# Joining the second graph product and the thirty update steps of a two-layer graph network in one block

**Trace summary.** One profiled execution on the slowest core, in us unless ns is written; L12 is line 12 of the kernel. 1 busy time (PEld: TensorE's weight loads), 2 busy tenths in 40 slices (PEclk: granted clock), 3 DMA queues, 4 the chain that ended last, 5 costly groups with the idle time before them and its releaser, 6 DMA issues. The chain is left out here.

```text
span 1941.0 us, 41693 instructions
## 1 busy us (share of the span) xinstructions
PE 1790.1 (92%) x12628; PEld 1683.5 (87%) x12628; DVE 1619.5 (83%) x4235; ACT 1327.9 (68%) x2651; POOL 964.0 (50%) x1703
## 2 busy tenths in 40 slices
PE   5789999739999999869999979999999999999997
PEld 4578999739999999857888869999999999999997
DVE  5799877639999999748665559999999999999996
ACT  4334555326666666444555459999999999999995
POOL 2000145535555555440101127777777777777774
PEclk9999999859999999979999999999999999999999
DMA  8776779147888888443656400000000000000002
GB/s 295 245 257 196 220 197 203 59 145 229 238 230 228 233 236 236 115 166 118 196 171 203 136 12 2 2 2 2 2 2 2 2 2 2 2 2 2 2 2 72
DMA packets 97235, 226.26 MB, mean 117 GB/s; under 512 B 20897, under 2 KB 51363, under 8 KB 88620
## 3 DMA queue, kind: packets, MB, share of 16 engines
q1 hardware_dynamic: 82476, 206.33, 34.1%
q0 software_dynamic: 14592, 17.91, 4.8%
HBM read 204.43 MB, written 19.75 MB: 115 GB/s over the span
## 5 line engine op out<-in xcount | busy, mean ns | idle before, releaser
L2036 PE MATMUL ffn_psH<-ffn_w2h,ffn_vTh 128*128 128x256 f32 x1320 | 391.8, 297 | 1.5 <-DVE ffn_u L2092 1.5
L2036 PE MATMUL ffn_psH<-ffn_w2h,ffn_vTl 128*128 128x256 f32 x1320 | 373.2, 283 | 0.0
L2036 PE MATMUL ffn_psH<-ffn_w2l,ffn_vTh 128*128 128x256 f32 x1320 | 372.8, 282 | 0.0
L2125 POOL TENSOR_SCALAR ffn_vn<-ffn_vn,ffn_rstd,ffn_shift 128x256 f32<-128x256 f32 x540 | 299.8, 560 | 21.1 <-issue 1.2
L2080 DVE BATCH_NORM_STATS2 ffn_stats<-ffn_vn 128x6 f32<-128x256 f32 x780 | 285.2, 408 | 25.1 <-ACT ffn_vn L2062 24.0
L2092 DVE SCALAR_TENSOR_TENSOR ffn_u<-ffn_th,ffn_psH 128x512 f32<-128x512 f32 x390 | 264.3, 678 | 7.3 <-ACT ffn_th L2059 7.3
L2036 PEld LDWEIGHTS ffn_psH<-ffn_w2h,ffn_vTh 128*128 128x128 f32 x1320 | 252.1, 191 | 2.5 <-DVE ffn_u L2092 1.7
L2036 PEld LDWEIGHTS ffn_psH<-ffn_w2l,ffn_vTh 128*128 128x128 f32 x1320 | 252.4, 191 | 0.8
L2036 PEld LDWEIGHTS ffn_psH<-ffn_w2h,ffn_vTl 128*128 128x128 f32 x1320 | 251.7, 191 | 0.0
L2062 ACT ACTIVATE ffn_vn<-ffn_u 128x512 f32<-128x512 f32 x390 | 248.6, 637 | 0.8 <-DVE ffn_u L2092 0.8
L2059 ACT ACTIVATE ffn_th<-ffn_psH 128x512 f32<-128x512 f32 x390 | 232.8, 597 | 1.6 <-PE ffn_psH L1999 1.6
(11 more groups left out here) (242 smaller groups left out, 4992.1 us busy)
## 6 DMA issues: line engine op xcount, KB each, us to landing
g_raw<-in_adjt SPq DMA_DIRECT2D x168, 384.0 KB, 4.6
g_raw<-in_wide SPq DMA_DIRECT2D x78, 512.0 KB, 4.3
moe_w1raw<-in_wall SPq DMA_DIRECT2D x33, 1024.0 KB, 5.2
moe_w2raw<-in_wall SPq DMA_DIRECT2D x33, 1024.0 KB, 5.9
moe_b<-in_eb SPq DMA_DIRECT2D x33, 128.0 KB
g_raw<-in_adjl SPq DMA_DIRECT2D x14, 256.0 KB, 2.7
g_raw<-in_narrow SPq DMA_DIRECT2D x13, 256.0 KB, 2.7
xn_rows<-rt_hn SPq DMA_DIRECT2D x8, 384.0 KB, 4.4
```

What stands on the lines that cost most here:

```text
L2036: last = pe.matmul(psH[w % R][:, q * D:(q + 1) * D], a[:, w % R, q * KD + k, :], b[:, k, :], start=(k == 0 and j == 0), stop=(k == KD - 1 ...
L2125: last = pool.tensor_scalar(vn[:, t, :], vn[:, t, :], rstd[:, s:s + 1], shift[:, s:s + 1], ALU.mult, ALU.add)
```

**Starting point.**

| what | value |
|---|---|
| median of 3 runs | 1944.17 us (1943.8 to 1944.34) |
| the profiled execution | 1942.8 us, its span 1941.0 us |
| granted TensorE clock, mean of the span | 0.973 of full speed |
| PE / DVE / ACT / POOL busy | 92% / 83% / 68% / 50% |
| chain that ended last | PE 28%, DVE 5%, POOL 3%, issue 3%, ACT 2% (it is followed back only to the steps block's start) |
| first graph block | 0 to about 400 us |
| experts and standardising | to about 879 us |
| second product | 879.5 to 1134.1 us |
| steps block | 1141.6 us to the end |

**Task.**

```python
# layer 0
x = x + relu(A_norm @ (layernorm(x) @ W.T))        # A_norm = d^-1/2 (adj + I) d^-1/2
x = x + mixture_of_experts(layernorm(x))           # 8 experts, top 2
# layer 1
s = layernorm(x) @ W1.T + b1
s = (s - mean(s, axis=0)) / (std(s, axis=0, ddof=1) + 1e-6)
x = x + A_norm1 @ s                                # the second product
h = layernorm(x)
for _ in range(30):                                # the thirty steps
    h = h + 0.01 * tanh(h)
    h = h * sigmoid(h)
    h = layernorm(h) * lw + lb
    h = h @ W.T + b
x = x + h
```

**Patch.**

1. `support` has two result buffers: `psS[0]` as before, `psS[1]` in the free half of the PSUM bank of `psD`. The support steps are spaced evenly (13 in q = 0, 14 in q = 1, all done at i = 10), panel 0's column sum is taken at i = 0, its fold and its `degrees` at i = 1. PE's `degrees(0)` waits for 14 copied support tiles, and odd support tiles from 14 on wait until DVE has read the degrees.
2. The second product and the steps are one block. The steps (class `Steps`) have no barrier before them and no slots with identity products: slot 13 is the turn after the last product. Their PSUM banks and their `vT`, `vTh`, `vTl`, `th`, `u` are lent by the product's accumulators, `raw`, `hi` and `lo`.
3. A panel p < 6 that has left the product makes its first update at once, on whole panels (1024 elements a partition): tanh behind `normalise` at 17, SiLU at 21, scale and shift at 26 on ACT; update at 17, statistics at 20, aggregate at 21 on DVE; four more small POOL instructions. `evict(p)` also waits for the SiLU of panel p - 1, since the update is kept in `out_t`.
4. The last panel is taken out at slots 0 to 11 of the steps: evict at 0 (ahead of the slot's own work), turn back at 2, add at 3, statistics at 4, normalise and tanh at 6, update at 7, SiLU at 8, statistics at 9, scale and shift at 11.
5. Pairs of items are now counted from the first chained item, 13, so item pairs are (13, 14), (15, 16), where they were (0, 1), (2, 3), ... (12, 13), (14, 15).

The diff, cut (the class `Steps` is `steps_block` with the lines shown changed; its instructions and their order in a slot are the same):

```diff
-        psS = psR[:, 0:D]
+        psS = (psR[:, 0:D], psT[:, PT - 1, D:2 * D])
...
         def support_steps(q, i):
             if q == 0:
-                return [i] if i < 8 else [2 * i - 8, 2 * i - 7]
-            return [18 + i] if q == 1 and i < 10 else []
+                return [i]
+            if q == 1 and i < 11:
+                return [CHUNKS + 2 * i, CHUNKS + 2 * i + 1] if i < 4 else [CHUNKS + 4 + i]
+            return []
+        AHEAD_OF_DEGREES = CHUNKS + 1
...
-                    if i == 1 and q >= 1:
+                    if i == (0 if q == 1 else 1) and q >= 1:
                         column_sum(q - 1)
...
-                        if i == 2:
+                        if i == (1 if q == 1 else 2):
                             fold(q - 1)
...
-                if t >= 1:
-                    pe.wait_ge(sup_done, t)
+                if t >= 2:
+                    pe.wait_ge(sup_done, t - 1)
+                if t % 2 and t >= AHEAD_OF_DEGREES:
+                    pe.wait_ge(deg_added, 1)
...
             def degrees(q):
                 pe.wait_ge(folded, q + 1)
+                if q == 0:
+                    pe.wait_ge(sup_done, AHEAD_OF_DEGREES)
...
-                    if i == 3 and q >= 1:
+                    if i == (1 if q == 1 else 3) and q >= 1:
                         degrees(q - 1)
...
+class Steps:
...
+        def closes(m, lag):
+            return chained(m, lag) and ((m - lag - G) % 2 == 1 or m - lag == ALL - 1)
...
+        def tensor(pe, m):
+            if G <= m < END and (m - G) % 2 == 0:
+                for w in (m, m + 1):
+                    gr = w % G
+                    if w < 2 * G:
+                        pe.wait_ge(ready, gr * Q // panels[1] + 1)
...
+                    elif w % R == 3:
+                        pe.wait_ge(x_done, panels[0] - 1)
+                    else:
+                        pe.wait_ge(evicted, panels[0] - (w % R != 0))
...
+        banks = ([acc[0][:, 0], acc[1][:, 0], acc[1][:, 1], psT[:, 2:4].rearrange("p q n -> p (q n)")],
+                 [psT[:, 0:2].rearrange("p q n -> p (q n)"), psM[:], psV[:], acc[0][:, 1]])
...
+        SLOTS_FROM = TURNS + 1
+        END = SLOTS_FROM + steps.end - steps.first
...
             def evict(p):
                     act.wait_ge(tr_done, p)
+                    act.wait_ge(v1_done, p)
...
+            def tanh(p):
+                tiles = tiles_of(p)
+                act.wait_ge(h_done, p + 1)
+                act.activation(update[:, 0:len(tiles) * D], z[...], ACT.Tanh).then_inc(th1_done, 1)
+            def silu(p):
+                act.wait_ge(u1_done, p + 1)
+                act.activation(z[...], update[:, 0:len(tiles) * D], ACT.Silu).then_inc(v1_done, 1)
+            def make_ready(p):
+                act.wait_ge(shift1_done, p + 1)
+                for i, t in enumerate(tiles_of(p)):
+                    last = act.activation(z[:, t, :], z[:, t, :], ACT.Identity, scale=rstd1[:, i:i + 1],
+                                          bias=shift1[:, i:i + 1])
+                last.then_inc(ready, 1)
...
                 if ended(m, 17) is not None:
                     normalise(ended(m, 17))
+                    tanh(ended(m, 17))
+                if ended(m, 21) is not None:
+                    silu(ended(m, 21))
+                if ended(m, 26) is not None:
+                    make_ready(ended(m, 26))
+                if last_panel(m, 0):
+                    evict(PANELS - 1)
...
+                if slot_of(m) is not None:
+                    steps.scalar(act, slot_of(m))
...
-def steps_block(nc, g, ffn, h0, out):
...
-            def slot(n, m, rounds):
-                if m < G:
-                    if m >= R:
-                        pe.wait_ge(u_done, n - R + 1)
-                    for q in range(Q):
-                        last = pe.matmul(psH[m % R][:, q * D:(q + 1) * D], g.ident[:], h0[:, m * Q + q, :],
-                                         start=True, stop=True)
-                    last.then_inc(mm_done, 1)
-                    return
...
-            act.activation(warm[:], w2[:, 0, 0:1], ACT.Silu)
```

More of the change, by code:

```diff
@@ L451, in copy_support @@
                 act.wait_ge(xmm_done, t + 1)
-                act.activation(s_row[:, t, :], psS, ACT.Copy).then_inc(sup_done, 1)
+                act.activation(s_row[:, t, :], psS[t % 2], ACT.Copy).then_inc(sup_done, 1)
             def column_sum(q):
@@ L1207, in second_graph_block @@
+def second_graph_block(nc, g, x_rows, w1, b1, wide, narrow, z, weights, ffn, out):
     with ExitStack() as ctx:
@@ L1226, in second_graph_block @@
         shift = sb("g1_shift", [P, WT])
+        stats1 = sb("g1_stats1", [P, WT, 6])
+        mv1 = sb("g1_mv1", [P, WT, 2])
+        veps1 = sb("g1_veps1", [P, WT])
+        rstd1 = sb("g1_rstd1", [P, WT])
+        mr1 = sb("g1_mr1", [P, WT])
+        shift1 = sb("g1_shift1", [P, WT])
+        update = out_t[:].rearrange("p k n -> p (k n)")
         half = sb("g1_half", [P, KD])
@@ L1260, in second_graph_block, with rounds @@
         w_loaded, wlw_done, lbm_done, delta_done = sem("w_loaded"), sem("wlw"), sem("lbm"), sem("delta")
-        w2_done, w2h_done = sem("w2"), sem("w2h")
+        w2_done, w2h_done, w2l_done = sem("w2"), sem("w2h"), sem("w2l")
+        th1_done, u1_done, v1_done, st1_done, aggr1_done = sem("th1"), sem("u1"), sem("v1"), sem("st1"), sem("aggr1")
+        eps1_done, rstd1_done, mr1_done, shift1_done, ready = (sem(n) for n in ("eps1", "rstd1", "mr1", "shift1", "ready"))
+        def rounds(t):
+            return t.rearrange("p a (b n) -> p (a b) n", n=2 * D)
+        banks = ([acc[0][:, 0], acc[1][:, 0], acc[1][:, 1], psT[:, 2:4].rearrange("p q n -> p (q n)")],
+                 [psT[:, 0:2].rearrange("p q n -> p (q n)"), psM[:], psV[:], acc[0][:, 1]])
+        banks = ([b.rearrange("p (c n) -> p c n", n=P) for b in banks[0]], banks[1])
+        lent = [rounds(t).rearrange("p r (c n) -> p r c n", n=P) for t in (raw[:, 4:6], hi[:, 0:4], lo[:, 0:4])]
+        lent += [rounds(raw[:, 0:2]), rounds(raw[:, 2:4])]
+        steps = Steps(sb, sem, g, ffn, z, out, banks, lent, (PANELS, WT),
+                      (evicted, x_done, ready, w2_done, w2l_done, var_done))
         def tiles_of(p):
@@ L1280, in ended, with slot_of, last_panel @@
             p = (m - after) // NT - 1
-            return p if (m - after) % NT == 0 and 1 <= p < PANELS else None
+            return p if (m - after) % NT == 0 and 1 <= p < PANELS - 1 else None
+        SLOTS_FROM = TURNS + 1
+        END = SLOTS_FROM + steps.end - steps.first
+        def slot_of(m):
+            return m - SLOTS_FROM + steps.first if m >= SLOTS_FROM else None
+        def last_panel(m, at):
+            return m == SLOTS_FROM + at
         def item(m):
@@ L1303, in _ @@
                     sp.dma_start(bias[:], b_in).then_inc(w_loaded, 16)
+            steps.sync(sp)
         @block.scalar
@@ L1347, in _ @@
                     normalise(ended(m, 17))
+                    tanh(ended(m, 17))
[5 more added lines that the diff above has]
+                    evict(PANELS - 1)
+                if last_panel(m, 6):
+                    normalise(PANELS - 1)
+                    tanh(PANELS - 1)
+                if last_panel(m, 8):
+                    silu(PANELS - 1)
+                if last_panel(m, 11):
+                    make_ready(PANELS - 1)
+                if slot_of(m) is not None:
+                    steps.scalar(act, slot_of(m))
                 if m == 2 * NT + 4:
@@ L1396, in aggregate, with first_update, first_statistics, first_aggregate @@
                 last.then_inc(aggr_done, 1)
+            def first_update(p):
+                tiles = tiles_of(p)
+                dve.wait_ge(th1_done, p + 1)
+                dve.scalar_tensor_tensor(out=update[:, 0:len(tiles) * D], in0=update[:, 0:len(tiles) * D], scalar=0.01,
+                                         in1=z[:, tiles[0]:tiles[-1] + 1, :].rearrange("p t d -> p (t d)"),
+                                         op0=ALU.mult, op1=ALU.add).then_inc(u1_done, 1)
+            def first_statistics(p):
+                dve.wait_ge(v1_done, p + 1)
+                if p >= 1:
+                    dve.wait_ge(aggr1_done, p)
+                for i, t in enumerate(tiles_of(p)):
+                    last = dve.bn_stats(stats1[:, i, :], z[:, t, :])
+                last.then_inc(st1_done, 1)
+            def first_aggregate(p):
+                if p >= 1:
+                    dve.wait_ge(shift1_done, p)
+                dve.wait_ge(st1_done, p + 1)
+                for i in range(len(tiles_of(p))):
+                    last = dve.bn_aggr(mv1[:, i, :], stats1[:, i, :])
+                last.then_inc(aggr1_done, 1)
             def variance():
@@ L1466, in _ @@
                     aggregate(ended(m, 10))
+                if ended(m, 17) is not None:
+                    first_update(ended(m, 17))
+                if ended(m, 20) is not None:
+                    first_statistics(ended(m, 20))
```

(19 more changed lines are left out.)

396 lines of the change are left out of this document (199 added, 197 removed).

**Effect.** Change in run time: -1.5%.

The median of four runs is 1915.02 us (1912.36 to 1918.21) against 1943.99 (four runs, 1940.29 to 1944.34): 0.9854 of the time, 95% interval 0.9841 to 0.9867, so 29.0 us less. The forecast was 1908.4, between 1900 and 1921. The sign, the range and the term of the border held; the terms of the pairs, of support and of the last panel's way out did not. The time is near that of the rival "pairs change nothing", 1915.4, and that is in part luck, since this rival still counts 5 us for support and 1.5 for the way out.

A forecast was written before the change was run, and what follows sets the result against it. It took PE and DVE as full in the steps, with a hole and slow start before them. Border -25.3, way out +1.5, pairs -7, support -5 make -35.8 us from 1942.8: 1907.0, as median 1908.4, range 1900 to 1921.

The forecast's parts named there:

- the border: Between second product and steps: joining them brings item 16's plain product from 1170.0 to 1144.7 us, 25.3 us less.
- the pairs: POOL's new pairing in the steps: tiles ahead of the power, PE waits less; 7 us less, bounds 0 and -12.
- support: Sweep 1, two result buffers: 1.2 us a tile instead of 1.67, DVE's low parts start 5 us earlier.
- the last panel's way out: Slots 16 to 24 of the steps: its ACT and DVE work in queues with little slack adds 1.5 us (0 to 6.6).
- pairs change nothing: Rival, steps: the waits come from the loop's length, not from the power; 1915.4 us, chance 0.24.
- the cover: Wide panels of the second product: eight splits in flight hide the new ACT and DVE work, over 10 us.
- The next aggregate ends at 1538.21 + 0.25, so veps would be at 1538.65: Pairs, POOL in the steps: tiles would then run from 1538.95 to 1540.05, one microsecond earlier.
- The bound of the waiting: Steps: PE's waiting, about 0.8 us in 26 slots, 12 us in all, the most the pairs could gain.
- It stays: Support's 5 us lead lasts, since DVE is nearly full behind it and PE is full later.
- 6 x 5.4 less 28.8: Slower rival: 5.4 us a panel on six, uncovered, turns 28.8 us of gain into over 0.2% loss; chance 0.04.
- the bound of support: Sweep 1: at most 11 us gained, from 26 tiles at 0.42 us each with no stall of ACT.
- The clock rival: Border: PE's clock falls in the 2 us lull between transposes and first product, losing 3.5 us; 1912, chance 0.04.

The follow-up runs named there:

- e2: Changed kernel with its support part undone, the joined block and new pairs staying; 1916.6 us, ratio 0.9867.
- e6: Changed kernel with POOL's scale and shift of the tiles moved ahead of the veps of the same slot; 1891.0 us, ratio 0.9736.
- e7: Changed kernel with POOL's power in the steps replaced by a subtraction, so the norm's scale is another number; 1898.3 us, ratio 0.9778.
- e11: Changed kernel with tanh, SiLU and statistics done twice in panels 0 to 4, the second time into unused tiles; 1916.5 us, ratio 0.9864.
- e3: Changed kernel with panel 0's sum at chunk 2 instead of 0, fold and degrees at chunk 3, degrees behind the 18th support tile; 1906.1 us, ratio 0.9815.
- e10: Changed kernel with POOL's tiles ahead of the veps and the pairing of the kernel before; 1893.8 us, ratio 0.975.

**Why the prediction was right, and where it was not.**

**The border, -25.3 us: right, -24.3.** From the first product of the second graph product to the first plain product of the steps it is 266.1 us, 290.4 before. (The 26.6 us between 1170.0 and 1143.4 hold 2.3 that this execution was ahead when the stage began.) In e2, with the first block of before, it is 265.0 us, 25.4 less. The steps came out nearly one by one. PE lost 1.01 us in the narrow panel (0.7 + 0.4 were expected), at the place named:

```profile
1128.23 0.39 PE L1851 MATMUL g_acc<-g_hi,g_sh 128*128 128x256 f32 x1 [1.01 <-DVE g_lo L1659]
...
1125.52 1.06 ACT L1593 ACTIVATE g_out_t<-l_z 128x1024 f32<-128x1024 f32 x1
...
1126.62 1.23 DVE L1688 SCALAR_TENSOR_TENSOR g_out_t<-g_out_t,l_z 128x1024 f32<-128x1024 f32 x1 [2.77 <-ACT g_out_t L1593]
```

DVE stands 2.77 us before the update, which waits for the tanh, with the low part behind it. A tanh of 1024 elements takes 1.06 us (1.0 assumed). The first product was foreseen at 1138.3 and came at 1137.26, item 16's at 1144.7 and at 1143.38; counted from the start of the second product both came about 1 us later than foreseen. That comes of the second product, which is 2.8 us longer than before where 1.1 was foreseen. 1.01 us of it is the wait shown, 0.64 another wait for a low part, at a time when no panel had left the product, so that it isn't the new work's:

```profile
879.91 0.77 PE L1851 MATMUL g_acc<-g_hi,g_sh 128*128 128x512 f32 x1 [0.64 <-DVE g_lo L1659]
```

The rest I can't place; in the ten other profiles of the joined block the second product takes 255.2 to 256.1 us, 1.0 to 1.9 longer than before. The table load is still there, on ACT inside the product now (at 965.07, ahead of the first SiLU and not of the tanh), 1.28 us under the cover.

**The last panel's way out, +1.5 us: nothing.** From the first plain product to the last it takes 0.5 us less than before, and with the pairing of before (e5) 0.6 more. That the queues of slots 16 to 24 had the room is my reading; no run has this way out alone.

**The pairs, -7 us: wrong, 0 to -1.** The mechanism was half right (the tiles follow POOL's list, not only the loop, as e6 and e7 show), and the step that failed is "The next aggregate ends at 1538.21 + 0.25, so veps would be at 1538.65". That aggregate was an exception. The ones before it on DVE, from the trace of before:

```profile
1532.87 0.24 DVE L2098 BATCH_NORM_AGGREGATE ffn_mv<-ffn_stats 128x2 f32<-128x6 f32 x2
...
1534.85 0.24 DVE L2098 BATCH_NORM_AGGREGATE ffn_mv<-ffn_stats 128x2 f32<-128x6 f32 x2
...
1536.83 0.24 DVE L2098 BATCH_NORM_AGGREGATE ffn_mv<-ffn_stats 128x2 f32<-128x6 f32 x2
```

They are 1.98 us apart; the one at 1538.21 comes after 1.38, since its slot has no low part. In the new order the tiles are rid of all that stood between veps and them, two other tiles, the power and the multiplication (1537.57 to 1539.90, 2.33 us), but wait for the aggregate of one item later, and that takes back 1.98. With the usual distance the tiles would start at 1537.27 + 1.98 + 0.30 = 1539.55 instead of 1539.90: 0.35 us earlier, not 0.95. This is worked out from the trace; what the runs show is the total, 757.6 us with the old pairs and 756.5 with the new. A wait in the kernel after shows the new chain:

```profile
1544.55 0.24 DVE L1386 BATCH_NORM_AGGREGATE ffn_mv<-ffn_stats 128x2 f32<-128x6 f32 x2
...
1544.99 0.20 POOL L1397 TENSOR_SCALAR ffn_veps<-ffn_mv 128x4 f32<-128x4 f32 x1 [1.56 <-DVE ffn_mv L1386]
1545.29 1.11 POOL L1407 TENSOR_SCALAR l_z<-l_z,ffn_rstd,ffn_shift 128x256 f32<-128x256 f32 x2
...
1546.45 0.66 PE L1307 MATMUL g_acc<-ident,l_z 128*128 128x128 f32 x4 [0.35 <-POOL l_z L1407]
```

POOL stands 1.56 us for the aggregate with two tiles behind it whose scale has been known since the last slot, and PE waits for just these. A removed instruction was priced; the wait that stayed in front was not. The Trainium skill ("PSUM — Partial Sum Buffer", Engine vs sequencer instructions) says that these engines' queues are strict first in, first out; the trace agrees, and e6 is the price of it here, 21.5 us.

**The bound of the waiting, 12 us: too small.** It was worked out as 51.3 - 50.4 us in 26 slots, with 0.45 us for a plain item over a split one. But that 0.45 is the difference of two unlike times: the 1.89 us of the eight plain products run to the end of the last one, the 1.4 of a split item from start to start. Where PE waits for nothing, in e6, the starts are:

```profile
1506.53 0.60 PE L1307 MATMUL g_psT<-ident,l_z 128*128 128x128 f32 x4
...
1510.27 1.03 PE L1307 MATMUL g_acc<-ident,l_z 128*128 128x128 f32 x8
...
1512.57 1.89 PE L1335 MATMUL g_acc<-ffn_w,g_raw 128*128 128x256 f32 x8
1514.30 0.60 PE L1307 MATMUL g_psT<-ident,l_z 128*128 128x128 f32 x4
```

The plain item has its 1.89 us here too, without any wait, but the next instruction starts 1.73 us behind its start, where a split item takes 1.44 (1508.83 to 1510.27). From transposes to transposes it is 3.74 us without a plain item and 4.03 with one: 0.29 more. So 13 x 3.74 + 4 x 0.29 = 49.8 us, 1.5 under the 51.3, 22.5 us over 390 items, and e6 gave 21.5.

**Support, -5 us: wrong, 2.3 by the ratio of e1 (0.6 to 4.1).** The tiles do follow each other at 1.19 us, and ACT's wait was in the sum (4 us found, at most 5 allowed). What wasn't is what PE does behind it: 4.08 us without work, then half the clock. Where the clock stayed whole and x's second piece came as late as in the run before (e11), the last copy ends at 56.4 us, and the prediction's 57.2 was about right. Where it fell, in the kernel after, it ends at 60.0, though x came 1.9 us earlier. "It stays" is right in e3, where all of the 9.4 us at the first product arrive at the last, but not always: in e6, e7 and e11 the first product on lows stands 3.6 to 4.2 us earlier than in the profile of after and the last product of the first sweeps only 0.6 to 2.4 us. Their granted clock is 0.66 from 80 to 100 us, in that of after 0.83.

**The sum.** On the same chip as before, e2 (the change without support) has 25.3 us less and e1 (support alone) 2.3 less, together 27.6; the change has 29.0 (25.9 to 30.9 by the interval of its ratio). In the terms of the forecast that is about -25 at the border instead of -25.3, nothing instead of +1.5, about -1 at most instead of -7, about -2 instead of -5. The error of 6.6 us is that of the pairs and of support, and the range held because the border is most of the gain. Two slips in the working change nothing: 6 x 5.4 less 28.8 is 3.6 us and so just under the 0.2%, and the 0.42 us a tile in the bound of support should be 1.67 - 1.225, near 0.445, which makes the bound 11.6. I had given "pairs nothing" 0.24 and should have given it more: that POOL had idle time ahead of the veps was listed as speaking for it, and it was the cause.

**The clock rival** (1912, the clock falling in the short lull at the border) didn't come: 1.00 in both windows. The clock fell elsewhere, behind a hole that I had priced as a mere wait.

**What to carry to other kernels.**

When an engine works on several items at once, put what is ready ahead of what waits for a later one: an instruction with nothing left to wait for, queued behind a wait, is as late as that wait. In the profile this looks like an idle engine off the critical path (116.9 us of it here) and small waits of the bottleneck for the same engine; the two are read together. To price a reordering, write down for the old and the new list which wait stands last in front of the wanted instruction, and take its time from an ordinary slot, not from the one where the stall was found. And when a change opens a hole of some microseconds in TensorE's work, price the slow clock after it too. Last, compare a stage from its own first to its own last instruction: the 26.6 us read at one point of the two traces were 24.3 of this stage and 2.3 of what lay before it.

**What the runs showed of the hardware that I had not expected.**

The clock after such a hole is not a fixed price. 4.03 to 4.08 us of idle PE ahead of the 14th support tile stand in six profiles. In two of them (after, e1) the clock was 0.50 to 0.61 for some 15 us behind it, in e5 0.50 in the five microseconds from 35 us and 0.95 after, in e6 and e7 0.67 and 0.66 in those five and 0.99 to 1.00 after, in e10 0.85 and then 0.80. In e11, where the idle time was 3.37 us, it didn't fall at all. The first product on lows moved with it, from 57.0 to 61.3 us. The Trainium skill ("TensorE: Matmul & The Clock Gate", Part 1: The HAM clock gate) says of the rise to the full clock that its point varies from run to run; the profiles show that the fall and its length vary too. What it costs a single program can be seen in e1, whose ten runs of one kernel lie between 1936.2 us at a mean clock of 0.971 and 1943.7 at 0.965.

The second piece of x arrives at either of two times: in nine profiles 6.2 to 6.5 us after its issue, with its first tile normalised at 17.7 to 18.0 us, and in five 8.0 to 8.6 us after it, with that tile at 19.4 to 20.0. That shifts all that follows by about 2 us, as much as several of the effects in dispute, which is why the stages were compared from their own first to their own last instruction.
